# Turned-back values move to the bank of the narrow transposes, the wide value products of both halves come first, and VectorE converts the mask row

**Profile.** How to read it: one execution, slowest core, us unless ns; L and a number is a source line. 1 busy time by engine, 2 the same in 40 slices (tenths; PEclk the granted TensorE clock), 3 DMA queues, 4 the chain that set the end, 5 groups by cost and what they waited for, 6 DMA issues and landing times. The chain is left out here.

```text
span 692.5 us, 22545 instructions
## 1 busy us (share of the span) xinstructions
PE 569.6 (82%) x6555; PEld 480.7 (69%) x6556; DVE 528.2 (76%) x1761; ACT 450.1 (65%) x1115; POOL 464.0 (67%) x907
## 2 busy tenths in 40 slices
PE   3899999999999999999999720899999999989200
PEld 2677777777777777777777520789999999989100
DVE  3788988888888888888888535467778777866287
ACT  3689888888888888888888621334444444434074
POOL 6323777777777777777777666278888888868400
PEclk9999999999999999999999955799999999999755
DMA  8910111111111111111110002233333333322199
GB/s 227 303 44 23 42 39 41 36 40 40 40 40 40 40 40 40 40 37 40 40 36 27 26 29 63 59 84 89 83 90 88 85 86 89 92 73 82 60 361 326
DMA packets 60552, 54.79 MB, mean 79 GB/s; under 512 B 9261, under 2 KB 51058, under 8 KB 60512
## 3 DMA queue, kind: packets, MB, share of 16 engines
q1 hardware_dynamic: 44224, 30.18, 15.5%
q0 software_dynamic: 8416, 17.06, 7.4%
q10 hardware_dynamic: 7872, 7.06, 3.6%
HBM read 32.01 MB, written 22.71 MB: 79 GB/s over the span
## 5 line engine op out<-in xcount | busy, mean ns | idle before, releaser
L644 POOL DMA_INDIRECT expert_in<-pay,dest x128 | 130.5, 1019 | 52.9 <-issue 52.1
L395 POOL DMA_INDIRECT expert_out<-ye,to x135 | 136.7, 1013 | 31.8 <-POOL to L391 18.3
L432 PE MATMUL ps_s<-xeT,w1e 128*128 128x128 f32 x1080 | 146.0, 279 | 1.0 <-ACT xeT L406 0.4
L432 PEld LDWEIGHTS ps_s<-xeT,w1e 128*128 128x128 f32 x1080 | 133.0, 194 | 3.5 <-issue 2.0
L411 ACT ACTIVATE sg<-ps_s 128x256 f32<-128x256 f32 x135 | 51.7, 383 | 90.1 <-PE ps_s L432 90.1
L979 DVE TENSOR_TENSOR prob<-ps_s,smax 128x1024 f32<-128x1024 f32 (+1 forms) x128 | 96.4, 794 | 2.2
L476 DVE TENSOR_TENSOR ff<-sg,ps_s 128x256 f32<-128x256 f32 x135 | 56.9, 421 | 52.8 <-ACT sg L411 39.4
L971 DVE TENSOR_REDUCE smax<-ps_s 128x16 f32<-128x1232 f32 x64 | 91.7, 1434 | 2.4 <-PE ps_s L771 2.4
L618 POOL TENSOR_TENSOR rstd<-vare,neg_half 128x2 f32<-128x2 f32 x71 | 50.6, 713 | 53.4 <-DVE vare L957 53.3
L490 DVE TENSOR_SCALAR w1e<-w_s 128x512 f32 x135 | 76.5, 566 | 6.5 <-PE ps_s L432 4.6
L694 ACT ACTIVATE prob<-prob 128x1232 f32<-128x1232 f32 x64 | 78.0, 1219 | 0.0
(11 more groups left out here) (147 smaller groups left out, 1511.9 us busy)
## 6 DMA issues: line engine op xcount, KB each, us to landing
xe<-expert_in SPq DMA_DIRECT2D x135, 66.0 KB
yk<-expert_out SPq DMA_DIRECT2D x32, 256.0 KB, 6.0
ctxT<-in_ctx ACTq DMA_DIRECT2D x64, 96.0 KB
out<-x_all SPq DMA_DIRECT2D x16, 256.0 KB, 5.5
expert_out<-ye,to POOLq DMA_INDIRECT x135
w_s<-in_L_ffn_W SPq DMA_DIRECT2D x2, 1024.0 KB, 10.5
expert_in<-pay,dest POOLq DMA_INDIRECT x128, 2.4
w_s<-in_L_ffn_W SPq DMA_DIRECT2D x8, 128.0 KB, 5.4
```

The costliest lines, as they stand in the source:

```text
L395: pool.indirect_dma_start(out=expert_out[:, :], out_offset=bass.IndirectOffsetOnAxis(ap=to[:, s.slot(-3), :], axis=0), in_=ye[:, s.slot(-3 ...
L432: last = pe.matmul(ps_h[:, s.slot(0), c * P:(c + 1) * P], w1e[:, s.slot(0), c * P:(c + 1) * P], xeT[:, s.slot(0), :], start=True, stop=True)
L644: pool.indirect_dma_start(out=expert_in[:, :], out_offset=bass.IndirectOffsetOnAxis(ap=dest[:, s.slot(-8), c:c + 1], axis=0), in_=pay[:, s ...
```

**Old kernel.**

| | kernel before |
|---|---|
| median of 3 runs | 694.17 us |
| the profiled execution, its own time | 694.38 us |
| its span in the profile | 692.5 us |
| TensorE busy, 100 to 300 us | 186.7 us of 200 |
| VectorE busy, 100 to 300 us | 174.1 us of 200 |
| ScalarE busy, 100 to 300 us | 176.8 us of 200 |
| GpSimd busy, 100 to 300 us | 147.6 us of 200 |
| granted TensorE clock, 100 to 300 us | 1.00 |

**Reference program.**

```python
# x: (64, 128, 128)  ctx: (64, 77, 96)  mask: (64, 77)
h = layernorm(x)
q, k, v = h @ Wq, ctx @ Wk, ctx @ Wv          # 16 heads of 8
s = einsum('bhid,bhjd->bhij', q, k) * 8 ** -0.5
s = where(mask, s, -max)
a = softmax(s, -1)
x = x + tanh(g_xattn) * (einsum('bhij,bhjd->bhid', a, v) @ Wo)

h = layernorm(x)
g = softmax(h @ Wg)                            # 8 experts, the best 2 are taken
y_e = (silu(h @ W11[e]) * (h @ W12[e])) @ W2[e]
x = x + tanh(g_ffn) * sum over the best 2 of (weight * y_e)
```

**Change tried.** The turned-back values go to `ps_c[:, 0:2P]`, ahead of the narrow transposes in the same bank, where they were in `ps_ao[:, 2P:4P]`; TensorE's wait for the normalised output (`onorm_done`) now stands ahead of the narrow transposes and not ahead of the wide ones. The value products are issued as wide products of both halves and then narrow products of both halves, with the wait for the copy of `ps_c` between them. The mask row is converted by VectorE, just ahead of the maximum of the scores, and no longer by ScalarE.

```diff
@@ -132,7 +132,6 @@
         vare = sb("vare", [P, UNROLL, 2])
         neg_mean = sb("neg_mean", [P, UNROLL, 2])
         neg_half = sb("neg_half", [P, 2])
-        unmasked = sb("unmasked", [P, 1])
         rstd = sb("rstd", [P, UNROLL, 2])
         shift = sb("shift", [P, UNROLL, 2])
         lrt = sb("lrt", [P, 2, 3, E])
@@ -665,9 +664,6 @@
                 act.dma_start(gains[:, 1:2], g_ffn.unsqueeze(0).to_broadcast([P, 1])).then_inc(s_g, 16)
 
                 def step(s):
-                    if s.at(-2):
-                        act.wait_ge(s_mask, 16)
-                        act.wait_ge(const_dve, 2)
                     if s.at(-1):
                         act.wait_ge(s_g, 32)
                         act.activation(gains[:, :], gains[:, :], ACT.Tanh).then_inc(const_act, 1)
@@ -709,13 +705,6 @@
                     if s.has(3) or s.has(-4):
                         need(act, s, xt_done)
                         act.activation(xt[:, s.par(0), :], ps_t[:, 0:2 * P], ACT.Copy).then_inc(xt_copied, 1)
-                    if s.has(1):
-
-                        need(act, s, sc_done, -3)
-
-                        row = mask_u8[:, bass.ds(s.n(1), 1), :] if s.looped else mask_u8[:, s.n(1):s.n(2), :]
-                        act.activation(mrow[:, s.slot(1), :], row.rearrange("p a m -> p (a m)"), ACT.Identity,
-                                       bias=unmasked[:, 0:1], scale=MASKED).then_inc(mrow_done, 1)
                     if s.has(-5):
 
                         if s.looped or s.has(-9):
@@ -773,8 +762,9 @@
                         last.then_inc(sc_done, 1)
                     if s.has(-2):
                         need(pe, s, ot_copied)
+                        need(pe, s, pc_copied, -1)
                         for r in range(2):
-                            last = pe.transpose(ps_ao[:, (2 + r) * P:(3 + r) * P], oT[:, r * P:(r + 1) * P], ident[:, :])
+                            last = pe.transpose(ps_c[:, r * P:(r + 1) * P], oT[:, r * P:(r + 1) * P], ident[:, :])
                         last.then_inc(ob_done, 1)
                     if s.has(2):
 
@@ -790,7 +780,6 @@
 
                         pr = prob[:, s.par(-1), :]
                         need(pe, s, exp_done)
-                        need(pe, s, onorm_done)
                         for c in range(NC_A):
                             dst = (ps_ao, ps_bw)[c // 4]
                             if c == 4:
@@ -800,12 +789,12 @@
                                 last.then_inc((pa_done, pb_done)[c // 4], 1)
                     if s.has(-1) or s.has(-2):
                         need(pe, s, pc_copied, -1)
+                        need(pe, s, onorm_done)
                         last = None
                         if s.has(-1):
                             for c in range(NC_B):
                                 last = pe.transpose(ps_c[0:RB, c * P:(c + 1) * P], pr[:, HEADS * KA + c * RB:HEADS * KA + (c + 1) * RB], ident[:, :])
                         if s.has(-2):
-                            need(pe, s, onorm_done)
                             last = pe.transpose(ps_c[:, 2 * P:3 * P],
                                                 onorm[:, s.par(-2), :, :].rearrange("p h d -> p (h d)"), ident[:, :])
                         last.then_inc(pc_done, 1)
@@ -832,12 +821,13 @@
                             for j in range(4):
                                 c = 4 * r + j
                                 pe.matmul(ps_ao[j * OW:(j + 1) * OW, r * P:(r + 1) * P], vb[:, 0, c, :],
-                                          probT[:, c * P:(c + 1) * P], start=True, stop=False)
-                            need(pe, s, pc_copied)
+                                          probT[:, c * P:(c + 1) * P], start=(r == 0), stop=False)
+                        need(pe, s, pc_copied)
+                        for r in range(2):
                             for j in range(4):
                                 c = 4 * r + j
                                 last = pe.matmul(ps_ao[j * OW:(j + 1) * OW, r * P:(r + 1) * P], vb[0:RB, 1, c, :],
-                                                 probT[0:RB, (NC_A + r) * P:(NC_A + r + 1) * P], start=False, stop=True)
+                                                 probT[0:RB, (NC_A + r) * P:(NC_A + r + 1) * P], start=False, stop=(r == 1))
                         last.then_inc(pv_done, 1)
                     if s.has(-2) or s.has(-6):
 
@@ -862,7 +852,6 @@
             @block.vector
             def _(dve):
 
-                dve.memset(unmasked[:, :], -MASKED)
                 dve.memset(ps_t[:, 0:2 * P], 0.0)
                 dve.memset(ps_bw[:, D:D + 3 * E], 0.0)
                 dve.memset(ps_c[:, 0:3 * P], 0.0)
@@ -931,7 +920,7 @@
                     if s.has(-2):
 
                         need(dve, s, ob_done)
-                        o = ps_ao[:, 2 * P:4 * P].rearrange("p (a o) -> p a o", o=OW)
+                        o = ps_c[:, 0:2 * P].rearrange("p (a o) -> p a o", o=OW)
                         dve.reciprocal(out=rden[:, s.par(0), :].rearrange("p (a i) -> p a i", i=2),
                                        in_=o[:, :, 2 * HD:2 * HD + 2]).then_inc(rden_done, 1)
                     if s.has(4):
@@ -964,6 +953,13 @@
                         dve.tensor_tensor(out=pick[:, s.par(-6), :, :], in0=iota_e[:, :, :],
                                           in1=ix8[:, s.par(-6), 0:TOPK].unsqueeze(2).to_broadcast([P, TOPK, E]),
                                           op=ALU.is_equal).then_inc(pick_done, 1)
+                    if s.has(1):
+                        if s.at(-1):
+                            dve.wait_ge(s_mask, 16)
+
+                        row = mask_u8[:, bass.ds(s.n(1), 1), :] if s.looped else mask_u8[:, s.n(1):s.n(2), :]
+                        dve.tensor_scalar(out=mrow[:, s.slot(1), :], in0=row.rearrange("p a m -> p (a m)"), scalar1=MASKED, scalar2=-MASKED,
+                                          op0=ALU.mult, op1=ALU.add).then_inc(mrow_done, 1)
                     if s.has(0):
 
                         sc = ps_s[:, :, 0:SW].rearrange("p g (h m) -> p g h m", m=M)
```

**Effect.** Change in run time: -1.8%.

The changed kernel takes 681.69 us (median of 4 runs, 680.38 to 682.35) against 693.67 us for the kernel before, measured beside it (4 runs, 692.22 to 695.91). The ratio is 0.9824, with a 95% interval from 0.9800 to 0.9847: 12.0 us or 1.8% faster. The profiled execution has a span of 680.6 us, 11.9 us less than before.

What follows compares the result with a forecast made beforehand. TensorE, without 0.40 us of waits, would reach 5.47 us a step, but GpSimd's 5.57 us bounds it: 5.58 to 5.60 us, 0.28 us less, 18 us over 64 batches; 694 less 18 is 676 us, range 669 to 689.

Steps and rivals of the forecast that it cites:

- TensorE sets the pace: Attention loop, 5.87 us a step: TensorE paces it and loses two waits, 0.18 and 0.22 us a step.
- 5.47 us a step: Attention loop: TensorE's own pace once its 0.40 us a step of waits are gone.
- The mask row costs ScalarE nothing and VectorE about 0.17 us: Attention loop: the mask row leaves ScalarE's idle time for VectorE, ahead of the maximum, nearest row 0.17 us.
- VectorE ends near 5.5 us a step: Attention loop: VectorE's 0.49 us a step wait for TensorE's last product has room for the mask row, hardly more.
- The sum: Attention loop: engine floors with waits counted as room, VectorE's 0.49 us a step and GpSimd's 0.30 to 0.33 us.
- GpSimd waits only 0.30 to 0.33 us a step for the variance: Attention loop: GpSimd can't go much below 5.57 us, so a step takes 5.58 to 5.60 us, 0.28 us less.
- The expert part is untouched: Expert part of the kernel: the change leaves it as it was.
- The way to the slower side: Attention loop: mask row makes VectorE pacemaker, 0.1 us more a step, about 700 us; chance 0.07 slower by over 0.5%.

**Why the prediction was right, and which of its steps was not.**

The prediction said 676 us, in a range from 669 to 689; measured were 681.7 us against 693.7 us before. The direction and the range held, the size of the gain was forecast as 18 us and is 12 us.

The main cause of the measured outcome: TensorE set the pace of the attention loop and stood still 0.40 us a step at two waits; the change removes both, and the loop falls from 5.88 to 5.69 us a step over 63 steps (11.9 us; from 100 to 300 us from 5.90 to 5.74 us). It stops there because of a loop through GpSimd and VectorE. VectorE, no longer held by TensorE, reaches its negated mean while GpSimd spreads the values, and this tiny instruction takes 0.51 us in place of 0.16: it ends only when GpSimd's has ended. GpSimd then waits 0.18 us a step for the variance behind it. With the spreading moved behind GpSimd's square root, and nothing else changed, the kernel took 670.9 us; with the negated mean and the variance made by reductions in the same place it took 671.1 us, and the negated mean 0.14 us.

Point by point:

- TensorE sets the pace, and its waits of 0.18 us for the normalised output and 0.22 us for the copy of the narrow transposes go: right. Neither is left before a product or a transpose in the trace. That this would give 5.47 us a step if nothing else were in the way can't be checked, since something always was; the fastest kernel measured ran at 5.53 to 5.56 us, with GpSimd's own row full.
- What the prediction didn't see is that these two don't add up. With only the order of the value products put back, the rest as changed, the kernel took 682.6 us, and with only the turned-back values put back into their old bank 681.0 us. Each time TensorE paid the wait out of the 0.31 us that it otherwise waits before the scores. Either change alone was enough to reach GpSimd's loop.
- The mask row costs ScalarE nothing and VectorE about 0.17 us, for which it has room: nearly right, it takes 0.19 us and moves the next start by 0.11 us. With it put back on ScalarE, the rest as changed, the kernel took 679.7 us, with an interval that holds that of the changed kernel; it is not what limits it.
- VectorE ends near 5.5 us a step: too high, though it did no harm. The sum took the wait for TensorE's last product out, but left in the one of 0.2 us for the turned-back values. Of the 5.73 us of a step after, 0.36 us are the stall of the negated mean (0.43 us to the next start on average, 0.07 us before) and 0.21 us that wait (7.3 us over 35 steps before the reciprocals); some 5.2 us are left.
- GpSimd waits only 0.30 to 0.33 us a step for the variance, so it can't go below 5.57 us, and a step takes 5.58 to 5.60 us: this is the step that failed. The bound of 5.57 us was right: 5.55 us from the square root to the end of the spreading, and 5.56 us a step with the spreading moved. But the sum took the whole wait for the variance as slack that could be used up. Of it 0.18 us a step can't be, since the variance comes behind an instruction that GpSimd's own last one holds. From 100 to 300 us the wait went from 0.35 to 0.19 us a step and no further. The gain came to 0.19 us a step on average where 0.28 was forecast. This could be read in the trace of before: in one step the spreading ended at 105.54 us and the negated mean began at 105.55 us, so that a gain of TensorE's would push them together; and around 70 us they already overlapped, with a negated mean of 0.40 us, a wait of 0.18 us and 5.73 us from one square root to the next.
- The expert part is untouched: nearly right, 304.4 us from the last maximum to the end before and 305.3 us after. The 0.9 us that the mask row gains at the start, where TensorE waited for it once, wasn't foreseen; it is as much as that part lost.
- The way to the slower side, VectorE as pacemaker and 700 us, did not come about. With the mask row on VectorE as the only change to the kernel before, it took 690.6 against 693.6 us; the loop kept its 5.88 us a step, and where these 3 us come from stays open.

Of the stall itself the Trainium skill, "SBUF — State Buffer", section "Who interferes with whom", says that VectorE and GpSimd share one pair of SBUF ports, that a `tensor_scalar` in a two-port mode contends for it and so does an instruction with two SBUF inputs when GpSimd's reads SBUF, that a `tensor_reduce` on trn2 never does, and that the second to come is blocked for the whole of the other's instruction. By that rule the negated mean as a scalar operation would be held, if it runs in such a mode, which no trace here shows, and as a reduction would not; the traces agree, with 0.51 us and 0.14 us in the same place, and with the comparison of two SBUF inputs that stretched from 0.16 to 0.26 us beside the spreading. Beside a scatter the traces do not show the hold over the whole instruction: with the spreading moved, the negated mean came 0.47 us after the start of a scatter of 0.96 us and still took 0.16 us.

**What to carry to other kernels.**

When an engine that sets the pace is relieved, don't take the others' waits as slack in full: find the loop that each wait belongs to, and ask what part of it comes back in every turn. Look beside VectorE's smallest scalar operations for GpSimd instructions that end just before them, since an earlier start makes them meet, and for the few steps in which they already do, as these show the pace that is left; a reduction in place of a scalar operation, or another place in GpSimd's row, took the stall away here for 11 us. And when two waits of one engine are removed together, test each alone: here either one gave the whole gain.

**What the runs showed of the hardware.**

- A scalar operation of VectorE over 128x2 elements took 0.48 to 0.56 us from 100 to 300 us in the changed kernel, where it began 0.11 to 0.19 us after a GpSimd product over 128x256 elements (0.64 us), and 0.16 us without it. It ended within 0.04 us of the end of the GpSimd instruction.
- The same two numbers by a reduction took 0.14 to 0.15 us beside that product.
- A VectorE instruction that is held this way shows as a longer duration, not as a wait: the lists of waits have no line for it.
- With GpSimd's scatter (0.96 us) the picture is less simple. With the mask row on ScalarE the scalar operation came 0.46 us after the scatter's start and took 0.55 us, to the scatter's end. With the spreading moved it took 0.16 us when it came 0.29 us after the start, and still 0.16 us at 0.47 us; in that same step the next scalar operation, 0.06 us later, took 0.40 us, to 0.03 us before the scatter's end:

```profile
286.88 0.96 POOL L643 DMA_INDIRECT expert_in<-pay,dest  x1 [0.31 <-issue]
...
287.35 0.16 DVE L945 TENSOR_SCALAR neg_mean<-mv 128x2 f32<-128x2 f32 x1
287.41 0.40 DVE L946 TENSOR_SCALAR vare<-mv 128x2 f32<-128x2 f32 x1
```

So a scatter doesn't hold it over its whole length, and the distance from the scatter's start alone does not tell when it does. What does was not found.
- The first scatter of a step took 1.18 to 1.20 us in place of 1.07 us in the 53 steps of the kernel with the mask row on ScalarE in which VectorE's product with two SBUF inputs had been running for 0.21 to 0.24 us when it began. With the spreading moved, two such scatters took 1.15 and 1.16 us, 0.26 us into that product, and three took 1.07 us, 0.39 us or more into it. That the product is the reason was not tested.
